# MLP stages fused with their layernorm, ternary MLPs as three bf16 parts, expert rows scattered back: one change to a four-layer audio-tower kernel

## The chip, the cores and the metric

The kernel is one program on one core of a Trainium2 chip. The metric is device time in microseconds (us) of that core, from the first instruction to the last. Three runs before the change took 2725.31, 2729.55 and 2731.16 us; the median, 2729.55 us, is what the change is compared with.

## The reference

The input is 16 samples of 2 x 4096 values. A patch embedding makes 16 x 128 tokens of 256 channels, and then eight layers are added one after another to the residual `h`, each applied to the layernorm of `h`:

```
h = tok(x)
h = h + L0_attn(ln(h))    # MLLA block: convolutions, linear attention, and at its end  x + fc2(gelu(fc1(ln(x)*g + b)))
h = h + L0_ffn(ln(h))     # relu(x @ Q(W1).T + b1) @ Q(W2).T + b2
h = h + L1_attn(ln(h))    # gated sum over the tokens of a sample
h = h + L1_ffn(ln(h))     # layernorm(gelu(x @ Q(W_fc).T)) * w + b, then @ Q(W_proj).T
h = h + L2_attn(ln(h))    # softmax attention
h = h + L2_ffn(ln(h))     # causal attention, then a mixture of experts
h = h + L3_attn(ln(h))    # mamba with quantised linears
h = h + L3_ffn(ln(h))     # mixture of attention heads
Q(W) = clip(round(W / (mean|W| + eps)), -1, 1)        # ternary: -1, 0 or 1
```

`d = 256`, the hidden width of every MLP is 1024. The mixture of experts has 8 experts with 512 slots each (4096 slots for 2048 tokens), top 2 of 8 by a softmax gate; a token beyond an expert's slots is dropped there. For each expert `gelu(rows @ W1 + b1) @ W2 + b2` is computed on its 512 rows; each row times its gate is added to its token. All inputs and outputs are float32.

## The kernel before

Activations lie with channels on the partitions: a tensor is [128, 2, 2048] (two chunks `c` of 128 channels, 2048 tokens), and tokens are worked in NG = 4 groups of G = 512. `h`, `x`, `a`, `b`, `c`, `d` are such tensors, `hid` holds 8 x 512 hidden values per partition for one group. PSUM has eight banks `ps[0]` to `ps[7]` of 512 float32 each.

The program is a chain of `Stage` blocks. A stage opens its semaphores, gives each engine its own instruction list, and ends at a barrier of all engines; at its start GpSimd clears the semaphores of the stage before it (L56), and only then does its own work of the stage. So nothing of one stage runs beside the next.

What the change touches, in order of the program:

- `layernorm` (L149 to L232), one stage: for all four groups GpSimd adds the two chunks (L183), TensorE multiplies with a constant averaging matrix (L171), VectorE subtracts the mean (L213), ScalarE squares (L193), TensorE averages the squares (L175), ScalarE takes Ln and Exp(-0.5 ..) (L197, L199; one table that holds both is loaded by hand at the stage's start, L187), VectorE scales (L219) and, with a bias, adds it (L225). The queue of SyncE brings the layer's weights at the same time (L161).
- `mlp` (L302 to L340), one stage, used for the MLLA block's MLP (Gelu) and for the bitnet MLP (Relu). For each group: eight up products of two 128x128x512 float32 matmuls (L313) into four banks in turn, the activation on ScalarE (L330), then eight times two down matmuls (L320), and VectorE adds the result to the residual (L514, L515, L746). TensorE does all up products of a group, then all down products.
- `ternary` (L703 to L736), one stage for each weight matrix: VectorE sums the absolute values (L717), TensorE averages over partitions (L736), VectorE compares twice (L729, L731) and writes the weights back as float32 -1, 0, 1. Nothing else runs in these stages.
- `absmean_ffn` (L787 to L893): layernorm, two `ternary` stages, then one stage: up products (L813), Gelu (L848), pairs of hidden chunks added on VectorE (L877), their mean (L822), centring (L884), squares (L861), their mean with eight matmuls (L830), Ln and Exp (L863, L865) without a table loaded by hand, scaling and bias on all eight hidden chunks (L887, L888), the down products (L838), and the residual (L893). TensorE's order is written out by hand, with the up products of the next group filling the waits of the present one.
- The mixture of experts (L1162 to L1480). `route` makes the top-2 choice and two tables of row numbers. GpSimd scatters the 2048 tokens twice (32 indirect DMAs of 128 rows of 1 KB, L1209) into `rows_in`, 4096 slots. `experts` runs the eight experts: SyncE brings an expert's rows (L1345) and weights, TensorE turns the rows (L1357), multiplies up (L1367), multiplies down (L1377, L1379), VectorE copies the result out of PSUM (L1425), ScalarE's queue stores it in slot order in `rows_out` (L1404). `combine` then gathers: GpSimd issues 32 indirect DMAs (L1452), one for each 128 tokens and choice, VectorE multiplies by the gates and adds (L1463, L1464), TensorE turns (L1477), VectorE adds to `h` (L1468).

## Time and profile before

| | us |
|---|---|
| median of three runs | 2729.55 |
| the profiled execution, whole | 2722.84 |
| its span, first to last instruction | 2721.1 |
| TensorE busy (75% of the span) | 2032.7 |
| VectorE busy (51%) | 1375.3 |
| ScalarE busy (43%) | 1171.1 |
| GpSimd busy (22%) | 608.3 |
| mean granted TensorE clock | 0.864 of full |

Busy time is the sum of the durations of an engine's instructions. Matmuls overlap in the array, so a busy TensorE isn't at its peak. Since the stages follow one another with a barrier between them, shares over the whole span say little: a change to one stage is read in the window of that stage. A matmul of float32 stands in the trace as two records, here called passes; a weight load (PEld) goes ahead of each. The granted clock is a share of 2.4 GHz; the levels seen are 1.0 and 0.5.

### The profile page before, as it was taken

The numbers are of one execution on the slowest core, as the hardware profiler recorded it, in microseconds if no ns is written. First come the engines' busy times: TensorE is split into PE (matmuls) and PEld (weight loads), VectorE is DVE, ScalarE is ACT, GpSimd is POOL, SyncE is SP. The second block draws the span as 40 slices with busy tenths as digits, with TensorE's granted clock in tenths as the row PEclk, the third lists the DMA queues.
The fourth block names the chain that finished last, engine by engine and source line by source line (L and its number), as shares of the span: only waits on it lengthen the run. The fifth ranks groups of instructions, "written<-read, shape, count | busy, mean of one in ns | idle before, by whom it ended". The sixth has DMA issues, their size and how long they took to land. (4 is left out here: it accounts for less than half of the span.)

```text
span 2721.1 us, 27760 instructions
## 1 busy us (share of the span) xinstructions
PE 2032.7 (75%) x7846; PEld 1094.0 (40%) x7870; DVE 1375.3 (51%) x2147; ACT 1171.1 (43%) x2797; POOL 608.3 (22%) x464
## 2 busy tenths in 40 slices
PE   5683997985798868786871899934366989987576
PEld 3251443432333434343441466612133555554255
DVE  4356112015444289627752000047876888887534
ACT  3562222143333348424740111114556777876323
POOL 1010000002000142133214000050004988881000
PEclk8896998997898989898995899955656999997787
DMA  2000000000000100000003222130003210200100
GB/s 90 0 0 0 0 31 0 0 16 31 0 0 16 62 1 1 16 0 0 1 1 117 77 93 93 47 94 0 0 3 62 62 33 30 62 1 1 64 16 32
DMA packets 28495, 78.62 MB, mean 29 GB/s; under 512 B 3551, under 2 KB 14312, under 8 KB 24696
## 3 DMA queue, kind: packets, MB, share of 16 engines
q1 hardware_dynamic: 20520, 62.94, 7.1%
q0 software_dynamic: 3072, 8.39, 1.1%
q10 hardware_dynamic: 4802, 6.02, 0.7%
q8 instruction: 53, 0.87, 0.1%
q14 instruction: 48, 0.39, 0.0%
HBM read 62.45 MB, written 14.89 MB: 28 GB/s over the span
## 5 line engine op out<-in xcount | busy, mean ns | idle before, releaser
L1837 PE MATMUL banks<-dbl,consts 128*128 128x512 f32 x512 | 242.6, 597 | 2.1 <-ACT a L1888 1.2
L1089 ACT ACTIVATE hid<-banks,neg 128x128 f32<-128x128 f32 x512 | 180.2, 380 | 140.2 <-DVE neg L1113 121.4
L1937 DVE TENSOR_TENSOR_SCAN hid<-banks,hid 128x1024 f32<-128x1024 f32 x86 | 196.5, 2285 | 20.6 <-ACT banks L1871 15.1
L1881 ACT ACTIVATE dbl<-banks,dbn 128x256 f32<-128x256 f32 x384 | 154.9, 478 | 83.7 <-PE banks L1828 83.7
L183 POOL TENSOR_TENSOR x<-h 128x512 f32<-128x512 f32 x32 | 39.5, 1266 | 621.4 <-POOLq L63 421.2
L1828 PE MATMUL banks<-consts,hid 128*128 128x128 f32 x688 | 100.0, 281 | 41.0 <-DVE hid L1937 23.4
L175 PE MATMUL banks<-hid,consts 128*128 128x512 f32 x240 | 113.6, 629 | 17.5 <-ACT hid L193 17.5
L187 ACT ACT_TABLE_LOAD x15 | 19.2, 1283 | 241.6 <-PEq L63 241.6
L313 PE MATMUL banks<-x,weights 128*128 x256 | 115.0, 608 | 10.4 <-ACTq L325 5.6
L1828 PEld LDWEIGHTS banks<-consts,hid 128*128 128x128 f32 x688 | 81.0, 143 | 94.7 <-DVE hid L1937 52.2
L1379 PE MATMUL banks<-w,hid 128*128 128x256 f32 x512 | 119.1, 386 | 0.0
L247 PE MATMUL banks<-x,weights 128*128 x224 | 105.3, 630 | 16.9 <-ACTq L253 15.4
L1367 PE MATMUL banks<-c,w 128*128 128x512 f32 x256 | 114.1, 604 | 1.4 <-DVE c L1418 1.4
L330 ACT ACTIVATE hid<-banks,vecs 128x512 f32<-128x512 f32 x64 | 44.0, 687 | 164.9 <-PE banks L313 164.9
L1837 PEld LDWEIGHTS banks<-dbl,consts 128*128 128x128 f32 x512 | 88.1, 192 | 66.0 <-issue 62.2
L1089 ACT ACTIVATION_READ_ACCUMULATOR hid<-banks,neg 128x1 f32 x512 | 112.1, 219 | 0.0
L320 PE MATMUL banks<-hid,weights 128*128 128x512 f32 x256 | 111.2, 592 | 0.0
L171 PE MATMUL banks<-x,consts 128*128 128x512 f32 x80 | 59.3, 902 | 61.1 <-POOL x L183 60.8
L1379 PEld LDWEIGHTS banks<-w,hid 128*128 128x128 f32 x512 | 94.6, 190 | 22.2 <-issue 10.6
L1113 DVE TENSOR_REDUCE neg<-banks 128x8 f32<-128x1024 f32 x64 | 78.4, 1225 | 47.1 <-PE banks L1036 31.8
L1922 POOL TENSOR_TENSOR hid<-inv,x 128x1024 f32<-128x1024 f32 x42 | 98.6, 2367 | 7.2 <-PE banks L1828 6.2
L1400 ACT ACTIVATE hid<-banks,vecs 128x512 f32<-128x512 f32 x64 | 44.0, 688 | 130.1 <-PE banks L1367 129.3
(418 smaller groups left out, 4294.0 us busy)
## 6 DMA issues: line engine op xcount, KB each, us to landing
w<-in_moe SPq DMA_DIRECT2D x16, 1024.0 KB
x<-b_rows SPq DMA_DIRECT2D x32, 256.0 KB, 3.2
weights<-in_L_ffn SPq DMA_DIRECT2D x1, 4104.0 KB, 12.6
weights<-in_L_ffn SPq DMA_DIRECT2D x2, 2048.0 KB, 7.7
rows_in<-c SPq DMA_DIRECT2D x2, 2048.0 KB, 9.5
c<-rows_in SPq DMA_DIRECT2D x8, 512.0 KB, 8.9
rows_out<-d ACTq DMA_DIRECT2D x8, 512.0 KB, 9.6
scale<-b_rows SPq DMA_DIRECT2D x16, 256.0 KB, 3.2
```

The costliest lines, as they stand in the source:

```text
L175: mm = nc.tensor.matmul(var[g], k.const("avg"), sq[:, g * CC + c], start=c == 0, stop=c == CC - 1)
L247: mm = nc.tensor.matmul(banks[m % nb][:], w[:, c, m * P:(m + 1) * P], groups(src[:, c], g), start=c == 0, stop=c == kc - 1)
L313: mm = nc.tensor.matmul(up[m % 4][:], w1[:, c, m * P:(m + 1) * P], groups(src[:, c], g), start=c == 0, stop=c == CC - 1)
L320: mm = nc.tensor.matmul(down[m][:], w2[:, h, m * P:(m + 1) * P], hid[:, h], start=h == 0, stop=h == hc - 1)
L1089: ins = nc.scalar.activation(e[:, c, h * N:(h + 1) * N], src[:, h], ACT.Exp, bias=neg[:, c, h:h + 1], accum_out=tot[:, c, h:h + 1])
L1367: mm = nc.tensor.matmul(ps[2 + m % 4], w1[u][:, c, m * P:(m + 1) * P], xT[u][:, c], start=c == 0, stop=c == CC - 1)
L1379: mm = nc.tensor.matmul(dst, hid[:, m, q * P:(q + 1) * P], w2[u][:, m], start=False, stop=m == HC - 1)
L1828: mm = nc.tensor.transpose(hT[a][:, o:o + P], H[i % NH][:, c, at:at + N], k.const("ident"))
L1837: mm = nc.tensor.matmul(yT[a], k.const("ident"), zT[i % 2][:, 2 * a:2 * a + 2].rearrange("p b m -> p (b m)"), start=n == 0, stop=n == ST - 1)
L1881: ins = nc.scalar.activation(zT[i % 2][:, b], hT[u][:, t * C:(t + 1) * C], ACT.Copy, scale=dbn[:, g * BG + b, ST + n:ST + n + 1])
L1922: v.tensor_tensor(H[i % NH], dx[q % NP], wide(b_wide[n]), ALU.mult).then_inc(s["input_ready"], 1)
L1937: v.tensor_tensor_scan(fold(h), fold(dA[i % 2]), fold(h), 0.0, ALU.mult, ALU.add).then_inc(s["scanned"], 1)
```

## The change

Everything below is new or rewritten; the attention stages, mamba and the last layer are as before.

1. `Norm` holds the steps of a layernorm for one group. `normed_mlp` is one stage that interleaves, for each group, the layernorm of the next group with the MLP of the present one. TensorE's order: for step n (8 steps per group) the up product n, then the down product n-8; the mean of the next group ahead of step 1, its variance ahead of step 3. Only two up banks instead of four; down results alternate between two pairs of banks; `ps[0]` and `ps[1]` are for the norm. Ln and Exp of one group run on ScalarE between activations, with no table loaded by hand.
2. Ternary weights are made one stage ahead, in bf16, by VectorE steps inside `normed_mlp`: the MLLA block's MLP makes those of the bitnet MLP, the bitnet MLP makes those of `absmean_ffn`. The raw weights come by a DMA of 2 MB at that stage's start. The `ternary` stages of these two layers are gone.
3. The two ternary MLPs multiply with bf16 weights and split the moving operand in three bf16 parts (high, middle, low): six bf16 matmuls where two float32 matmuls (four passes) were. Each of x and hidden is split by ScalarE (two copies to bf16) and VectorE (two subtractions).
4. `absmean_ffn` is one stage. The second layernorm's gain goes into the split, its scale is applied after the down product, its bias is multiplied into the weights once. Pairs of hidden chunks and pairs of squares are added on GpSimd; the mean and the variance of the hidden values take four matmuls each.
5. Experts: a row in `rows_in` has four more values (1040 bytes): where its token's place in the result is, both gates, and which expert is the token's first. VectorE works out gate and target from them (about nine small instructions for each expert, `aim`), multiplies by the gate on the way out of PSUM (four instructions instead of two), and GpSimd scatters the results, four indirect DMAs of 128 rows per expert, into `rows_back` in token order. `combine` reads 4 MB with four plain DMAs, adds the two halves, turns and adds to `h`. The loops of `experts` are unrolled. Both tables are cleared beforehand, 8.3 MB instead of 4 MB, during the attention stage.

The core of the diff:

```diff
+    def root(self, act, j):
+        scale = self.k.scale[:, j % 4]
+        act.wait_ge(self.s["var_ready"], j + 1)
+        self.nc.scalar.activation(scale, self.var_bank, ACT.Ln, bias=self.k.eps(self.eps)).then_inc(self.s["log_ready"], 1)
+        act.wait_ge(self.s["log_ready"], j + 1)
+        self.nc.scalar.activation(scale, scale, ACT.Exp, scale=-0.5).then_inc(self.s["scale_ready"], 1)
...
-def mlp(k, src, w1, w2, b1, act, finish, hc=8):
+def normed_mlp(k, src, w1, w2, b1, act, finish, gain=None, bias=None, split=False, coming=None, raw=None, turned=None, eps=None):
...
+                def raise_(n):
+                    g, m = n // HC, n % HC
+                    if n >= 2:
+                        pe.wait_ge(s["hidden_ready"], n - 1)
...
+                        for i in range(3 if split else 1):
+                            moving = xs[:, g % 2, i, c] if split else at(x, g)[:, c]
+                            mm = nc.tensor.matmul(up[n % 2], w1[:, c, m * P:(m + 1) * P], moving, start=c == 0 and i == 0,
+                                                  stop=c == CC - 1 and (i == 2 or not split))
...
+                norm.mean(pe, 0, at(x, 0)), norm.var(pe, 0)
+                for n in range(NSTEP + HC):
+                    g, m = n // HC, n % HC
+                    if g + 1 < NG and m == 1:
+                        norm.mean(pe, g + 1, at(x, g + 1))
+                    if g + 1 < NG and m == 3:
+                        norm.var(pe, g + 1)
+                    if n < NSTEP:
+                        raise_(n)
+                    if n >= HC:
+                        lower(n - HC)
...
+                for n in range(NSTEP + 2):     # ScalarE
+                    if n < NSTEP:
+                        hidden(n)
+                    if split and 0 <= n - 1 < NSTEP:
+                        high(n - 1)
+                    if split and 0 <= n - 2 < NSTEP:
+                        middle(n - 2)
+                    if g + 1 < NG:
+                        if m == 1:
+                            norm.square(a, g + 1, at(x, g + 1))
+                        if m == 3:
+                            norm.root(a, g + 1)
+                        if m == 4 and split:
+                            x_high(g + 1)
+                        if m == 5 and split:
+                            x_middle(g + 1)
...
-def absmean_ffn(k, w):
+def absmean_ffn(k):
...
+                for g in range(NG):            # TensorE
+                    for m in range(HC + 2):
+                        if g + 1 < NG and m < HC:
+                            raise_((g + 1) * HC + m)
+                        if m >= 2:
+                            lower(g * HC + m - 2)
+                        if g + 2 < NG and m == 3:
+                            norm_mean(g + 2)
+                        if g + 2 < NG and m == 6:
+                            norm_var(g + 2)
+                    if g + 1 < NG:
+                        hidden_mean(g + 1)
+                    hidden_var(g)
...
+                for g in range(NG):            # ScalarE
+                    if g + 1 < NG:
+                        hidden((g + 1) * HC), hidden((g + 1) * HC + 1)
+                    high(g * HC)
+                    for m in range(HC):
+                        if m + 1 < HC:
+                            high(g * HC + m + 1)
+                        middle(g * HC + m)
+                        if g + 1 < NG and m + 2 < HC:
+                            hidden((g + 1) * HC + m + 2)
+                        square(g * HC + m)
+                        if g + 2 < NG:
+                            if m == 1:
+                                norm.square(a, g + 2, at(x, g + 2))
+                            if m == 4:
+                                norm.root(a, g + 2)
...
+                    if g + 1 < NG:
+                        negative_mean(g + 1)
+                    deviation(g)
...
+                for e in range(EXPERTS):       # GpSimd, experts
+                    u = e % 2
+                    pool.wait_ge(s["aim_ready"], e + 1)
+                    for q in range(Q):
+                        pool.wait_ge(s["out_ready"], 2 * e + 1 + q // 2)
+                        nc.gpsimd.indirect_dma_start(out=rows_back, out_offset=bass.IndirectOffsetOnAxis(ap=dest[:, u, q:q + 1], axis=0),
+                                                     in_=yo[u][:, q], in_offset=None).then_inc(sent[u], 16)
...
-                for j in range(2):             # GpSimd, combine
-                    nc.gpsimd.indirect_dma_start(out=rows[:, b % R, j], out_offset=None, in_=rows_out,
-                                                 in_offset=bass.IndirectOffsetOnAxis(ap=from_row[:, j, b:b + 1], axis=0)).then_inc(got[b % R], 16)
+            for i in range(2):                 # SyncE; ScalarE's queue the same for y[1]
+                sp.dma_start(y[0][:, i * B // 2:(i + 1) * B // 2], table[0, :, i * B // 2:(i + 1) * B // 2]).then_inc(rows_sem[i], 16)
```

The comments that name an engine are put in here; the diff has none. `deviation` is Ln and Exp of the hidden variance, after the four matmuls of `hidden_var`; `negative_mean` copies the hidden mean to SBUF after `hidden_mean`. The stage of `normed_mlp` has 29 semaphores and that of `absmean_ffn` 34, where `mlp` had 6 and the old `absmean_ffn` stage 15.

## Rows read from the trace of the kernel before

**Rows 1.** Windows of whole stages: from:to us, length, busy of each engine, PEclk, DMA share, GB/s.

```profile
262.50:397.30 134.80, 124.08 (x280) 54.35 (x280) 24.80 (x40) 38.17 (x54) 4.93 (x4) 0.97 0.00 0
397.30:545.10 147.80, 126.78 (x284) 55.84 (x284) 28.40 (x36) 33.04 (x50) 4.93 (x4) 0.91 0.04 14
670.90:875.00 204.10, 173.71 (x380) 72.11 (x380) 94.58 (x148) 70.62 (x101) 4.94 (x4) 0.92 0.03 11
1770.00:1820.90 50.90, 11.01 (x32) 4.64 (x32) 19.68 (x49) 0.00 (x0) 31.32 (x32) 0.53 0.39 93
```

**Rows 2.** Windows of parts of them: MLLA's MLP, bitnet's layernorm, its ternary, absmean's third group, experts.

```profile
282.30:397.30 115.00, 111.51 (x256) 49.09 (x256) 11.19 (x16) 26.94 (x37) 0.00 (x0) 0.99 0.00 0
397.30:415.40 18.10, 13.32 (x24) 5.51 (x24) 10.17 (x16) 11.03 (x17) 4.93 (x4) 0.80 0.32 116
415.40:430.90 15.50, 1.17 (x4) 1.00 (x4) 12.59 (x12) 0.00 (x0) 0.00 (x0) 0.50 0.00 1
760.00:800.00 40.00, 38.41 (x89) 16.13 (x88) 17.69 (x31) 14.87 (x21) 0.00 (x0) 1.00 0.00 0
1546.00:1770.00 224.00, 222.04 (x779) 139.27 (x777) 17.61 (x21) 42.35 (x59) 0.00 (x0) 1.00 0.25 85
```

**Rows 3.** Timeline, TensorE: start, length, engine, line, x count; float32 passes, then bf16 weight loads.

```profile
515.61 13.90 PE L313 MATMUL banks<-x,weights 128*128 x32
...
1912.39 0.15 PEld L247 LDWEIGHTS banks<-hid,wt 128*128 128x128 bf16 x1 [0.28 <-issue]
...
1916.66 1.43 PEld L247 LDWEIGHTS banks<-hid,wt 128*128 128x128 bf16 x7 [0.28 <-issue]
```

**Rows 4.** Timeline of ScalarE in absmean: Ln and Exp between squares and Gelu.

```profile
737.96 1.28 ACT L863 ACT_TABLE_LOAD   x1
739.26 0.69 ACT L863 ACTIVATE scale<-banks,consts 128x512 f32<-128x512 f32 x1
739.96 1.28 ACT L865 ACT_TABLE_LOAD   x1
741.26 0.63 ACT L865 ACTIVATE scale<-scale 128x512 f32<-128x512 f32 x1
```

**Rows 5.** Groups by line: x count, busy us, mean ns of one, idle before, releaser.

```profile
L1548 ACT ACTIVATE x<-x,consts 128x1024 bf16<-128x1024 f32 (+1 forms) x24 | 24.1, 1002 | 2.1 <-DVE x L1592 1.4
...
L887 DVE SCALAR_TENSOR_TENSOR a<-scale,vecs,a 128x512 f32<-128x512 f32 x16 | 12.0, 747 | 21.1 <-ACT scale L865 21.1
...
L731 DVE SCALAR_TENSOR_TENSOR weights<-weights,gamma,neg 128x2048 f32<-128x2048 f32 x4 | 9.4, 2351 | 0.1
```

**Rows 6.** Timeline at a layernorm stage's start, the stage before it having 15 semaphores.

```profile
875.01 1.28 ACT L187 ACT_TABLE_LOAD   x1 [19.57 <-PEq L63]
...
876.32 4.93 POOL L183 TENSOR_TENSOR x<-h 128x512 f32<-128x512 f32 x4 [200.22 <-issue]
...
879.74 0.69 DVE L213 TENSOR_TENSOR x<-h,banks 128x512 f32<-128x512 f32 x1 [5.02 <-PE banks L171]
```

**Rows 7.** Timeline of VectorE in the gated sum, alone and beside GpSimd's L781.

```profile
639.58 0.68 DVE L772 TENSOR_TENSOR c<-b,c  x1
...
641.31 1.44 DVE L772 TENSOR_TENSOR c<-b,c  x1 [0.33 <-POOL a L781]
```

**Rows 8.** Timeline, TensorE, after a wait of 4.2 us in absmean.

```profile
856.88 16.51 PE L838 MATMUL banks<-a,weights 128*128 128x512 f32 x32 [4.22 <-DVE a L888]
```

**Rows 9.** Timeline of VectorE: the last copy of the last expert's result.

```profile
1769.43 0.69 DVE L1425 COPY d<-banks 128x512 f32<-128x512 f32 x1 [7.78 <-PE banks L1379]
```

**Rows 10.** DMA issues: out<-in, queue, x count, KB of one, median us to landing.

```profile
weights<-in_L_ffn SPq DMA_DIRECT2D x1, 4104.0 KB, 12.6
weights<-in_L_ffn SPq DMA_DIRECT2D x2, 2048.0 KB, 7.7
...
rows_in<-b,to_row POOLq DMA_INDIRECT x32, 2.4
```

**Rows 11.** Groups by line: the scatters into the slots.

```profile
L1209 POOL DMA_INDIRECT rows_in<-b,to_row x32 | 34.1, 1066 | 59.7 <-issue 59.7
```

More of the change, by code:

```diff
@@ L345, with _ @@
+            @s.block.gpsimd
+            def _(pool):
+                for g in range(NG):
+                    norm.pair(pool, g, at(src, g), at(x, g))
 WIN, KW = 22, 45
@@ L812, in make @@
                     for c in range(CC):
-                        mm = nc.tensor.matmul(up[m % 4], w1[:, c, m * P:(m + 1) * P], groups(x[:, c], g), start=c == 0, stop=c == CC - 1)
+                        for i in range(3):
+                            mm = nc.tensor.matmul(up[n % 2], w1[:, c, m * P:(m + 1) * P], xs[:, g % 2, i, c], start=c == 0 and i == 0,
+                                                  stop=c == CC - 1 and i == 2)
                     mm.then_inc(s["up_ready"], 1)
-            make(0, first), make(0, second)
@@ new lines, in lower @@
+                def lower(n):
+                    g, m = n // HC, n % HC
+                    if m == 0 and g >= 2:
+                        pe.wait_ge(s["finished"], CC * (g - 1))
+                    pe.wait_ge(s["low"], n + 1)
+                    for c in range(CC):
+                        for i in range(3):
+                            mm = nc.tensor.matmul(down(g, c), w2[:, m, c * P:(c + 1) * P], hs[i][:, m], start=m == 0 and i == 0,
+                                                  stop=m == HC - 1 and i == 2)
+                    mm.then_inc(s["consumed"], 1)
@@ new lines, in hidden_mean @@
+                def hidden_mean(g):
+                    last = min(g + 2, NG)
+                    pe.wait_ge(s["centred"], CC * last)
+                    if g:
+                        pe.wait_ge(s["minus_ready"], g)
+                    for i in range(4):
+                        pe.wait_ge(s["hidden_paired"], 4 * g + i + 1)
+                        mm = nc.tensor.matmul(norm.mean_bank, k.const("avg"), pairs[:, i], start=i == 0, stop=i == 3)
+                    mm.then_inc(s["hidden_mean"], 1)
@@ L1159 @@
 SLOTS = EXPERTS * CAP
+ROW = C + 4
 def moe_block(k, w):
@@ L1335, in _, with combine @@
+def combine(k, rows_back):
+    nc, ps, h = k.nc, k.ps, k.h
+    y = [ap[:].rearrange("p c t -> p (c t)").rearrange("p (b n) -> p b n", n=C) for ap in (k.b, k.c)]
+    table = rows_back[0:2 * T].rearrange("(j p b) n -> j p b n", j=2, b=B)
+    with Stage(k, "rows_in0", "rows_in1", "summed", "turned", "added") as s:
+        rows_sem = (s["rows_in0"], s["rows_in1"])
         @s.block.sync
         def _(sp):
-            rows = lambda e: rows_in[e * CAP:(e + 1) * CAP] if isinstance(e, int) else rows_in[bass.ts(e, CAP)]
```

855 lines of the change are left out of this document (580 added, 275 removed).

## The prediction

> **What bounds the kernel now.** The page's busy line and its row of granted clock come first, but they average over stages that never overlap; so I read windows next, first of the whole stages that change, then of their parts. The reader is to see four places. The MLLA block's norm and MLP take 134.8 us, bitnet's 147.8, absmean's 204.1, the gathering after the experts 50.9 [rows 1]. In the MLPs TensorE is the bound: 111.5 of 115.0 us busy, and 38.4 of 40.0 in a steady group of absmean, at full clock [rows 2]. The layernorm and ternary stages in front are a chain across engines: TensorE is busy 1.2 of 15.5 us in ternary and nothing runs beside VectorE [rows 2]. The experts are TensorE's too, 222.0 of 224.0 us [rows 2]. The gathering is GpSimd's: 31.3 us busy for 32 issues, the rest of the 50.9 the gaps between them and the ends [rows 1].
>
> **Prices.** A float32 pass of 512 columns takes 0.43 us at full clock (13.90 for 32). A bf16 matmul of that width has its weight load 0.43 us behind the last one at half clock (0.15 and 0.28), and 0.215 at full clock (7 loads in 1.43) [rows 3]. So four passes, 1.72 us, become six bf16 matmuls, 1.29 us. On ScalarE one instruction of 512 is 0.69 us from PSUM with a bias, 0.63 from SBUF, and Ln followed by Exp without a table set by hand costs two loads of 1.28 [rows 4]; 1024 wide to bf16 it is 1.00 [rows 5]. VectorE: 0.68 for a sum of two in SBUF [rows 7], 0.75 with a factor as well [rows 5].
>
> **MLLA norm and MLP: +3.** To the first up product: from GpSimd's first pair to the first centring 3.4 us [rows 6], centring and the last square 2.0, variance 2.0, Ln, load, Exp 2.6, scale and bias 2.5, with 0.3 of clearing 12.8 us. Then TensorE has what it had, 111.5 busy [rows 2], and the norms of three groups with six passes each, 7.7. In group 0 no down products fill the wait for ScalarE: between the activations of step 3 and 4 lie three loads, Ln and Exp, 5.2 us, TensorE has two up products to go on with, 3.4, and with the activation itself it waits some 3. The end is 3. Sum 138, against 134.8. Later roots cost nothing: two steps of four products, 6.9 us, cover 5.2. The ternary work on VectorE is six instructions of 2048 columns, at most 2.35 us each [rows 5], all beside TensorE; on the path they would be 14.
>
> **Bitnet: -21.6.** The ternary stages go, but the start is longer. GpSimd clears 29 semaphores: from the table load to GpSimd's start it was 1.31 us for 15, 0.087 each [rows 6], so 2.5. Then 3.4 + 2.0 + 2.0 + 2.6 + 1.3 (no bias) and four steps of splitting x (1.0 + 1.3 + 1.0 + 1.3): the first up product starts 18.4 us in. Group 0 is ScalarE's: 8 x (0.69 + 0.63 + 0.63 + gaps 0.09) = 16.3, squares 1.3, root 3.9, x copies 2.0, and some 2 for VectorE's two weight sums, 4.6 us in one piece, in which the remainders wait: 25.5. Groups 1 and 2 are TensorE's: 96 x 0.215 + 6 x 0.43 = 23.2, while ScalarE has 23.5; two engines so close stall each other by 1.5: 24.7 each. Group 3 has 20.6, the down products that remain 10.3, the end 2. Sum 18.4 + 25.5 + 49.4 + 20.6 + 10.3 + 2.0 = 126.2, against 147.8. For less than nothing: if ScalarE's copies overlap (0.57 apart) group 0 loses 1; if every step waits 0.2 more, 6.4 are added.
>
> **Absmean: -11.** TensorE's group falls from 38.4 [rows 2] to 96 x 0.215 + 22 x 0.43 = 30.1, but it is no longer the bound. ScalarE per step: Gelu 0.60, high, middle, square 0.63 each, gaps: 2.6. The first up product starts at 17 (as in bitnet, but three semaphores to clear; square and centring of group 1 come between), the eight Gelus with one root between them end at 33, the hidden mean is there at 36. The cycle from the last middle part of one group to that of the next: low part 0.7, down product 1.3, hidden mean 3.4 and latency 0.3 (5.7); negative mean 0.6 beside hidden variance 3.4 (9.1); Ln, load, Exp 2.6, Gelu load 1.3, two Gelus 1.2, high, high, middle 1.9 (16.2); then 17.0 for seven steps. That is 33.2. A group with a norm to be made adds squares 1.2, root and Gelu load 5.2, x copies 2.0, and waits of 2.7 and 1.5, since the mean and variance stand on TensorE behind down products of the same step that ScalarE's parts have yet to feed: 12.7. Without Gelus it is 26.8. So the last middle parts end at 41.2 + 17.0 + 12.7 = 70.9, + 45.9 = 116.8, + 33.2 = 150.0, + 26.8 = 176.8, and low, down, variance, root and result add 11.3: 188. GpSimd's eight pairs per group, 1.24 each (four in 4.93) [rows 6], meet VectorE's sums: beside GpSimd the same sum took 1.44 instead of 0.68 [rows 7]. All of it on the path would be 4 x 8 x 0.76 = 24, none of it 0; VectorE has 2.1 us work in 2.6, so I take 5. 193 against 204.1.
>
> **Small ones.** The next stages begin with GpSimd clearing: gated sum 29 instead of 6, +2.0, and L2 attention 34 instead of 15, +1.7 [rows 6]. The scatter into slots stays 32 issues [rows 11]; rows of 1040 bytes are in no row of before: I take 0, as the 1 KB rows; the other end is each issue's busy time once more, +34, the lower end 0, as no issue goes. The 8.3 MB of clearing have the attention stage to land in. Experts: 0, TensorE's work is as before [rows 2]; aim is nine instructions of about 0.2 and the two more copies less than 1 us in a stretch of 31.9 per expert.
>
> **Gathering: -24.6.** The last result leaves PSUM at 1769.4 + 0.8 [rows 9]. GpSimd has two scatters left, 1.07 busy each [rows 11] and a short gap, and the last lands 2.4 after its issue [rows 10]: 1775. Four plain DMAs of 1 MB: 2 MB landed in 7.7 us, 4 MB in 12.6 [rows 10], so the first half is there at 1783 and the second at 1788. For each of four groups a sum over 1024, 1.3, eight turns, 2.7 (32 were 11.0 busy [rows 1]), and two additions, 1.4, partly overlapped: done at 1796.3, against the end of the old window, 1820.9. If the scatters wait or the reads take twice as long, 5 to 13 of this are lost.
>
> **Sum.** 3.2 - 21.6 - 11.1 + 2.0 + 1.7 - 24.6 = -50.4, against the profiled execution's own 2722.84 us: 2672.4. That one was 6.7 under the median of the three runs, so 2679 for the median.
>
> **A rule on table loads.** In rows 4 Ln starts 0.02 us after its load ends, so I price a switch 1.28. The Trainium skill (page "ScalarE: Activation LUTs", section "What ACT_TABLE_LOAD costs") puts a drain of about 1.38 us on top, 2.66 in all; by that the 33 loads counted under rival A below add an estimated 46 us, 2725. The rows are against it.
>
> **Rivals.** A: table switches cost more than the rows show, by 1.3 us each, the length of another load. Counted in program order bitnet has 8, absmean 22, MLLA's group 0 has 3: 33 x 1.3 = 43, 2722, no change to measure. For it: no row shows a switch between waits on other engines. Against: rows 4. Chance 5%. B: ScalarE and VectorE hand over slower than I take it and the lock with GpSimd counts whole: absmean gains nothing, bitnet half: 2679 + 11 + 11 = 2701. For it rows 7; against, the slack of 0.5 us in each step. 17%. C, slower: the split stages run at the low clock. TensorE waits 5 us between groups of absmean; after 4.2 us of waiting 32 passes took 16.51 instead of 13.90 [rows 8], and the ternary stage stood at 0.50 [rows 2]. At the low level the bf16 steps double: bitnet 18.4 + 26 + 2 x 46.5 + 41.3 + 20.6 + 2 = 201, absmean some 260, together +142: 2821. It is slower than before from about a third of the two stages at that level on. Against: a TensorE at half speed would be busy all the time, and in all busy windows of before it had 0.98 to 1.00 [rows 2]. 7%. D: the 1040-byte rows double the scatter's issue: 2713. 5%. The forecast has 66%, its own range 2655 to 2697 (what the handing over and the lock leave open).
>
> **How the numbers follow.** A change of 0.2%, 5.5 us, can be told from none. Faster: the forecast, B and D, 88%; the same: A, with half of its spread, 4%; slower: C and the rest, 8%. The range for eight in ten goes from 2650 to 2718.
>
> **What would show it.** Bitnet's stage near 126 us with ScalarE the busier in its first group; absmean near 193 with ScalarE busy some 30 of each 33 to 46 us and TensorE waiting for it at group ends; a last gather window of 26 us without indirect reads; GpSimd's first pair some 2.5 us after the table load behind each fused stage; L863's kind of pair, Ln and Exp, each with one load. Wrong if the granted clock in the fused stages is under 0.8, if a gap follows each load, or if indirect DMAs take longer than 0.96 us each.

## The result and the profile after

The changed kernel takes 2736.87 us, the median of 15 runs (2733.39 to 2738.96); the kernel before, run beside it, 2726.19 (2719.57 to 2734.29). The ratio is 1.0037, with a 95% interval of 1.0026 to 1.0047: slower by 0.4%, where 2679 and "faster" had been forecast. The profiled execution has a span of 2736.9 us, that of before 2721.1.

The two executions can be laid side by side by stage, because each block opens with GpSimd's pair sums of its norm. From one such first pair to the next, in us (the last column runs to the end of the span):

| | start | MLLA norm+MLP | bitnet | gated sum | absmean | attention | experts | rest |
|---|---|---|---|---|---|---|---|---|
| before | 262.8 | 135.0 | 147.8 | 125.6 | 205.2 | 244.5 | 700.8 | 899.5 |
| after | 265.3 | **164.6** | 127.7 | 126.4 | **228.2** | 244.8 | 674.1 | 905.9 |

Bitnet and the experts gained 46.8 us, about as worked out; MLLA and absmean lost 52.6, where 8 of gain had been forecast. The rest of the 15.8 lies in stages whose code is unchanged: 2.5 ahead of the first changed one, 6.4 behind the last, 1.1 in the gated sum and the attention.

The windows of after that answer to [rows 1] (from:to us, length, busy time of TensorE, weight loads, VectorE, ScalarE and GpSimd with counts, granted clock, DMA share, GB/s), each up to the next stage's first instruction:

```profile
264.80:427.50 162.70, 142.10 (x306) 60.68 (x306) 50.40 (x72) 55.32 (x75) 9.87 (x8) 0.91 0.04 13
427.50:557.00 129.50, 100.72 (x401) 42.74 (x410) 77.09 (x104) 82.92 (x129) 4.92 (x4) 0.91 0.05 18
683.30:909.50 226.20, 149.49 (x479) 58.74 (x488) 111.63 (x143) 123.76 (x184) 53.71 (x36) 0.86 0.00 0
1803.30:1830.60 27.30, 6.74 (x32) 5.70 (x32) 9.88 (x13) 0.00 (x0) 1.92 (x2) 0.62 0.41 164
```

In the first row GpSimd has eight pair sums where [rows 1] has four: there are two norms in this window. The timeline of after says the same (start, length, engine, line, operation, in brackets what ended the wait before it):

```profile
265.26 4.93 POOL L183 TENSOR_TENSOR x<-a 128x512 f32<-128x512 f32 x4 [61.13 <-SPq L63]
285.05 4.93 POOL L253 TENSOR_TENSOR x<-a 128x512 f32<-128x512 f32 x4 [14.86 <-POOLq L63]
```

L183 is the old `layernorm`, L253 the norm inside `normed_mlp`; both write x from a. The change replaced the call of `mlp` and left the call of `layernorm` ahead of it, whose result nothing reads.

In absmean's window no engine comes near to being the bound: TensorE is busy 149.5 of 226.2 us, ScalarE 123.8. The view of waits of after, 683 to 912 us, ordered by the total, tells who waits for whom (engine, tile and line that wait, then engine, tile and line that they wait for: us in all, times, longest):

```profile
PE banks L1114 <- DVE c L1274: 53.3, 20, 6.5
...
DVE rest L1270 <- ACT b L1192: 31.9, 11, 7.2
ACT minus L1185 <- PE banks L1126: 29.8, 4, 9.8
...
ACT a L1181 <- PE banks L1103: 15.6, 10, 3.1
...
ACT hid L1181 <- PE banks L1103: 13.2, 8, 3.5
ACT scale L282 <- PE banks L276: 10.8, 3, 4.7
...
ACT rstd L1204 <- PE banks L1136: 9.0, 4, 4.4
```

This is a ring: TensorE's down product (L1114) waits for VectorE's low part, this for ScalarE's parts, and ScalarE for the next up product (L1103), the hidden mean (L1126) and the norm's variance (L276) of TensorE, which stand in its program behind the waiting down product. One turn of it in the timeline of after:

```profile
784.94 0.59 PE L1114 MATMUL banks<-b,tern 128*128 128x512 bf16 x2 [2.87 <-DVE c L1274]
...
786.40 2.77 PE L1103 MATMUL banks<-d,tern 128*128 128x512 bf16 x6
...
789.21 0.60 ACT L1181 ACTIVATE hid<-banks 128x512 f32<-128x512 f32 x1 [3.48 <-PE banks L1103]
...
799.96 0.61 PE L1114 MATMUL banks<-b,tern 128*128 128x512 bf16 x2
800.06 0.60 ACT L1181 ACTIVATE hid<-banks 128x512 f32<-128x512 f32 x1 [3.28 <-PE banks L1103]
```

TensorE waits 2.87 us for the low part, makes the down product, and only then the up product for which the Gelu has waited 3.48. The up product itself takes 2.77 us for six bf16 passes, 0.43 apart, which is the half clock of [rows 3]; most of the other groups of six took 1.46. Not every wait ends that way: behind one of 3.15 us (down product at 729.72) five passes of the next up product took 1.24, which is the full clock.

The experts' end, timeline of after:

```profile
1802.62 0.88 DVE L1912 TENSOR_SCALAR d<-banks,gate 128x256 f32<-128x256 f32 x2 [7.67 <-PE banks L1857]
...
1805.04 0.96 POOL L1928 DMA_INDIRECT rows_back<-d,dest  x1 [0.30 <-issue]
1810.57 0.81 SPq L1945 DMA_DIRECT2D b<-rows_back  x2
...
1818.83 2.36 DVE L1958 TENSOR_TENSOR b<-b,c 128x1024 f32<-128x1024 f32 x2 [15.34 <-DMA c<-rows_back]
...
1829.08 1.29 DVE L1965 TENSOR_TENSOR h<-h,banks 128x512 f32<-128x512 f32 x2 [0.86 <-PE banks L1983]
```

From the last copy out of PSUM to the next stage it is 28.0 us here and was 51.5 ([rows 9] to the end of the last window of [rows 1]).

### The profile page after: what moved, and what is told of

It is laid out like the page before. It is cut to its first block and busy times, and to the rows that moved or that the text cites. A ratio compares the mean times of both kernels' runs of the same rounds, so it can differ in the third digit from the quotient of the medians.

```text
span 2736.9 us, 27995 instructions
## 1 busy us (share of the span) xinstructions
PE 2006.8 (73%) x8088; PEld 1080.4 (39%) x8130; DVE 1465.6 (54%) x2286; ACT 1286.4 (47%) x2978; POOL 661.9 (24%) x500
## 5 line engine op out<-in xcount | busy, mean ns | idle before, releaser
L312 PE MATMUL banks<-x,weights 128*128 x224 | 105.8, 633 | 17.0 <-ACTq L318 15.5
L1846 PE MATMUL banks<-a,w 128*128 128x512 f32 x256 | 113.1, 600 | 1.3 <-DVE a L1887 1.3
L175 PE MATMUL banks<-hid,consts 128*128 128x512 f32 x208 | 99.5, 635 | 17.5 <-ACT hid L193 17.5
L1590 DVE TENSOR_REDUCE neg<-banks 128x8 f32<-128x1024 f32 x64 | 78.4, 1225 | 47.5 <-PE banks L1513 32.3
L2443 DVE TENSOR_TENSOR_SCAN weights<-banks,weights 128x1024 f32<-128x1024 f32 x42 | 96.0, 2286 | 9.6 <-ACT banks L2377 9.6
L183 POOL TENSOR_TENSOR x<-h 128x512 f32<-128x512 f32 x24 | 29.6, 1264 | 285.5 <-issue 162.6
L171 PE MATMUL banks<-x,consts 128*128 128x512 f32 x64 | 49.0, 937 | 59.8 <-POOL x L183 59.8
L1887 DVE COPY a<-banks 128x1024 f32<-128x1024 f32 x8 | 9.8, 1225 | 149.5 <-PE banks L1835 149.5
L1928 POOL DMA_INDIRECT rows_back<-d,dest x32 | 30.7, 960 | 240.8 <-DVE d L1912 235.9
## 6 DMA issues: line engine op xcount, KB each, us to landing
weights<-in_L_ffn SPq DMA_DIRECT2D x1, 4104.0 KB, 12.5
```

Of the source, the lines that this page charges most:

```text
L171: nc.tensor.matmul(mean[g], k.const("avg"), groups(dst[:, 0], g), start=True, stop=True).then_inc(s["mean_ready"], 1)
L175: mm = nc.tensor.matmul(var[g], k.const("avg"), sq[:, g * CC + c], start=c == 0, stop=c == CC - 1)
L312: mm = nc.tensor.matmul(banks[m % nb][:], w[:, c, m * P:(m + 1) * P], groups(src[:, c], g), start=c == 0, stop=c == kc - 1)
L1590: nc.vector.tensor_reduce(neg[:, c], score_banks(c), AX.X, ALU.max, negate=True).then_inc(s["max_ready"], 1)
L1846: mm = nc.tensor.matmul(ps[2 + m % 4], w1[e % 2][:, c, m * P:(m + 1) * P], xT[e % 2][:, c], start=c == 0, stop=c == CC - 1)
L2443: v.tensor_tensor_scan(fold(h), fold(dA[i % 2]), fold(h), 0.0, ALU.mult, ALU.add).then_inc(s["scanned"], 1)
```

## The experiments

Ratios are to the kernel before, measured beside each (95% interval in brackets); the changed kernel has 1.0037. Stage times run from first pair to first pair, as above. Behind the same code they repeat to 0.1 us, in executions on different chips too: MLLA 144.0, bitnet 128.0 and the gated sum 126.1 in each of e1, e5, e6, e8, e10 and e12. So a stage's own change can be read more sharply than the total. Where the code ahead differs, an unedited stage shifts: MLLA's by 0.8 us, absmean's by 1.6 (195.7 in e5, 194.1 in e9), the gated sum's by up to 6.

**e1, the leftover layernorm.** Theory: it costs what it lasts.

```diff
-        layernorm(k, a, x, gain=k.vec("L0_attn_norm2_g"), bias=k.vec("L0_attn_norm2_b"))
```

> The changed kernel without the old layernorm call of MLLA's second norm, whose result normed_mlp overwrites. Theory: the stage stands whole on the path, 19.6 us between its table load and the next stage's start in the trace, so the time falls by 19.6, less 0.1 for semaphores, to 2717. Rival: the stage only keeps TensorE at its level for what follows; without it the fused stage starts slower and gives back some 3 to 10 us, so 2720 to 2727.

2715.81 us, 0.9953 (0.9938 to 0.9968). MLLA's stage went from 164.6 to 144.0 us and nothing else moved by more than 1.3. From the old norm's first pair to the fused norm's it had been 19.8 us; these are gone, and 0.8 more. The rival, which had part of them given back, is out.

**e2, absmean as before.** `absmean_ffn` of the kernel before with its own layer, the ternary work for it taken out of bitnet's stage.

> The changed kernel with absmean as it was before (layernorm, two ternary stages, one float32 stage, weights loaded by its own layer), and bitnet's stage without the work of turning absmean's weights. Theory: absmean's fused stage is itself slower, 226.2 against 204.1 us in the profiles, and bitnet's group 0 loses the two weight sums (2 to 4 us), clearing before L2 attention 1.7: 25 to 28 less than the changed kernel, 2710. Rival: that absmean is 22 us slower is a matter of the granted clock in that one execution (0.86); then the old one is worth 11 us less at most in the wrong direction: no change or slower than the changed kernel, 2737 to 2750.

2696.76 us, 0.9893 (0.9874 to 0.9911): 40 less than the changed kernel, more than either side said. Absmean 203.0 instead of 228.2 (25.2), bitnet 125.6 instead of 127.7 (2.1, the work on absmean's weights): these are the theory's 25 to 28. The other 16 of the profiled executions lie in stages without an edit, 6.1 of them in the gated sum, which took 120.3 instead of 126.4. Its 50 us of dense products tell why; windows of e2, then of e1, from 20 us behind the stage's first pair:

```profile
572.95:622.95 50.00, 45.82 (x107) 19.77 (x105) 3.48 (x6) 25.93 (x41) 0.00 (x0) 1.00 0.00 0
```

```profile
556.50:606.50 50.00, 46.96 (x100) 20.27 (x99) 0.00 (x0) 22.05 (x33) 0.00 (x0) 0.91 0.00 0
```

With clock 1.00 TensorE had 107 passes done, with 0.91 only 100; before had 0.91 and 125.6 us. Chance between executions doesn't decide it: in the six that have the same code up to its end it was 126.1 each time. It goes with the code ahead; how, the runs do not explain.

**e3, the experts' change alone.** The kernel before with the scattered rows and the new combine, norms and MLPs as before.

> The kernel before with the change of the expert block alone (rows with their gates scattered, rows_back, combine); the norms and MLPs as before. Theory: the gathering's 23.5 us are gained whole: 2703. Rival: part is given back behind it, as the unchanged stages from L3 on took 6 us more in the changed kernel's profile: 2709.

2701.17 us, 0.9904 (0.9885 to 0.9922): 25.9 less than before, and the stage went from 700.8 to 675.9. The gain is whole, nothing is given back: the rest took 900.2 us (899.5 before).

**e4, one table load for Ln and Exp.**

```diff
+        self.nc.scalar.preload_act_table_set("natural_log_exp_and_others")
         self.nc.scalar.activation(scale, self.var_bank, ACT.Ln, bias=self.k.eps(self.eps)).then_inc(...)
```

The same line goes ahead of the Ln of `deviation`.

> The changed kernel with one table load by hand for the set that holds Ln and Exp, ahead of each Ln in the fused stages, in place of one load before Ln and one before Exp. 16 loads of 1.28 us go from ScalarE: 4 in MLLA, 4 in bitnet, 8 in absmean. Theory A (ScalarE's own time is on the path in absmean and in group 0 of the two others): absmean 8 x 1.28, MLLA 1 x 1.28, bitnet 2 x 1.28: 14 less, 2723. Theory B (in-order waits of TensorE set absmean's pace and ScalarE waits anyway): under 5 less, 2732 to 2737.

2732.93 us, 1.0017 (1.0005 to 1.0029), 4 less than changed. The trace has 12 loads less, not the 16 expected: MLLA 8 for 10, bitnet 4 for 8, absmean 14 for 20, as the set was already in place at the first Ln of MLLA and of absmean. MLLA gained 2.3, bitnet 1.5, absmean nothing (229.5), though six loads, 7.7 us of ScalarE's time, are gone from it. They lie in absmean's waits: theory B holds there, so the pace is set elsewhere.

**e5, the order on TensorE in absmean.** On e1 (the leftover layernorm is gone here and in e6 to e8 and e10 to e12 as well). The same instructions, moved in three ways: each down product one step later, the norm's mean and variance ahead of the down product of their step, and the hidden mean ahead of the last three down products:

```diff
-                    for m in range(HC + 2):
+                    for m in range(HC + 3):
                         if g + 1 < NG and m < HC:
                             raise_((g + 1) * HC + m)
-                        if m >= 2:
-                            if g == 1 and m == 2:
-                                pe.wait_ge(s["bias_step"], 5)
-                            lower(g * HC + m - 2)
                         if g + 2 < NG and m == 3:
                             norm_mean(g + 2)
                         if g + 2 < NG and m == 6:
                             norm_var(g + 2)
-                    if g + 1 < NG:
-                        hidden_mean(g + 1)
+                        if g + 1 < NG and m == HC:
+                            hidden_mean(g + 1)
+                        if m >= 3:
+                            if g == 1 and m == 3:
+                                pe.wait_ge(s["bias_step"], 5)
+                            lower(g * HC + m - 3)
```

> Experiment e1 with another order on TensorE in absmean alone: each down product one step later (behind up product m+3 instead of m+2), the norm's mean and variance ahead of the down product of their step, and the hidden mean ahead of the last three down products. No instruction more or less. Theory (the in-order waits of TensorE set absmean's pace: Gelu waited 3.48, 3.28 us for an up product that stood behind a down product whose low part was not there yet, the hidden mean 8.49): some 8 us per group with an up product to come, 24 in all: 2692. Rival (ScalarE's and VectorE's own time and the lock with GpSimd set the pace): under 5 less, 2711 to 2716.

2682.47 us, 0.9837 (0.9822 to 0.9852): 33 less than e1, more than the theory asked. Absmean fell from 228.2 to 195.7. Its waits, in e5, 661 to 857 us:

```profile
ACT rstd L1203 <- PE banks L1135: 23.5, 4, 7.0
PE banks L1113 <- DVE c L1273: 21.9, 13, 6.1
...
ACT hid L1180 <- PE banks L1102: 6.0, 5, 2.8
...
ACT minus L1184 <- PE banks L1125: 4.9, 3, 3.3
...
ACT a L1180 <- PE banks L1102: 4.1, 4, 2.4
ACT scale L282 <- PE banks L276: 3.3, 1, 3.3
```

Gelu's waits fell from 28.8 to 10.1 us, the hidden mean's from 29.8 to 4.9, the norm variance's from 10.8 to 3.3, and TensorE's for the low parts from 53.3 to 21.9. Part of it came back in another place: ScalarE's waits ahead of the final Ln rose from 9.0 to 23.5. The three moves were made together, so what each is worth isn't shown. The whole stage by window of after, then of e5:

```profile
683.93:912.14 228.21, 149.49 (x479) 58.74 (x488) 111.53 (x142) 125.05 (x185) 53.70 (x36) 0.85 0.01 2
```

```profile
661.67:857.40 195.73, 140.12 (x478) 57.01 (x488) 112.72 (x142) 124.29 (x185) 54.95 (x36) 0.88 0.01 2
```

ScalarE, VectorE and GpSimd have the same work, within 1.3 us; TensorE has 9.4 us less for the same passes, fewer of them at the low level.

**e6 and e12, GpSimd's pair sums of hidden values and squares left out of absmean.** GpSimd keeps the four pair sums of the norm. TensorE sums eight hidden chunks and eight squares instead of four pairs each; e6 with the old order (on e1), e12 with the new one (on e5).

```diff
-                    for i in range(4):
-                        pe.wait_ge(s["hidden_paired"], 4 * g + i + 1)
-                        mm = nc.tensor.matmul(norm.mean_bank, k.const("avg"), pairs[:, i], start=i == 0, stop=i == 3)
+                    for i in range(HC):
+                        pe.wait_ge(s["hidden_ready"], HC * g + i + 1)
+                        mm = nc.tensor.matmul(norm.mean_bank, k.const("avg"), hid[g % 2][:, i], start=i == 0, stop=i == HC - 1)
```

> Experiment e1 with GpSimd's pair sums of hidden and squares left out in absmean: TensorE sums all eight over the partitions instead of four pairs, 8 float32 passes more per group (0.43 us each, 13.8 in all). Theory of the lock (VectorE's remainders took 1.25 to 1.75 us beside GpSimd instead of 0.68 to 0.75, and a Gelu or a low part waited for them): 10 less in spite of the passes, 2706. Rival (those delays are covered, TensorE's longer chain at each group's end is on the path): 5 to 10 more, 2721 to 2726.

> Experiment e5 with absmean's pair sums left out of GpSimd and eight passes instead of four on TensorE, as in e6. Theory of the lock (VectorE beside GpSimd is on the path once TensorE's order is mended): the time falls, by up to 5: 2678. Rival (the longer sums on TensorE at the turns, 2 x 4 passes of 0.43 per group, are on the path, the lock is covered): 5 to 14 more, 2688 to 2696.

e6: 2719.22, 0.9971 (0.9960 to 0.9981), absmean 237.6, 9.4 more than e1: the stage moved as the rival said, the total by 3.4 only. e12: 2679.47, 0.9833 (0.9819 to 0.9846), absmean 197.2, 1.5 more than e5: neither side's size. VectorE is slower beside GpSimd; VectorE's low parts by line, in after, then in e6:

```profile
L1274 DVE TENSOR_TENSOR c<-rest,b 128x512 bf16<-128x512 f32 x32 | 30.3, 949 | 0.1
```

```profile
L1272 DVE TENSOR_TENSOR c<-rest,b 128x512 bf16<-128x512 f32 x32 | 21.9, 685 | 0.3 <-ACT b L1195 0.2
```

Over the whole stage VectorE is busy 111.5 us beside GpSimd and 93.6 without: 18 us. The stage did not fall by them, since TensorE's longer sums came in their place: in e6 the extra passes cost 9.4 net, in e12 they and the 18 us all but cancel. The two were not taken apart further. The passes kept TensorE busy for 24.0 us more in e6 (173.5 for 149.5) and 20.2 in e12 (160.3 for 140.1), taken here as the most that they can have cost; by that the lock's own price on the path is somewhere from 0 to 14.6 us with the old order and from 0 to 18 with the new one. The Trainium skill (page "SBUF — State Buffer", section "SBUF: two separate sides") has the rule: a VectorE operation with two inputs in SBUF and a GpSimd operation that reads SBUF exclude each other for a whole instruction. The trace agrees: the 1.75 us that some low parts took is their own 0.68 and most of a pair sum of 1.27.

**e7, bitnet fused in float32.** `split=False`, and the ternary weights kept as float32.

> Experiment e1 with bitnet's fused stage in float32: the ternary weights are kept as float32, no parts are made, each product is one float32 pass again. It tells the splitting from the fusing. Theory: bitnet's gain comes from both: fused alone TensorE needs 111.5 + 7.7 and a start of 12.8, as MLLA's fused stage, 141 to 145 us instead of the 128.0 from GpSimd's first pair to the next stage's: 14 more, 2730. Rival: the splitting gives nothing, since TensorE stands at half clock where it waits for parts: no change, 2716.

2722.26 us, 0.9985 (0.9975 to 0.9996). Bitnet 139.7 instead of 128.0 (split) and 147.8 (before): fusing brings 8.1, splitting 11.7. The total lost 6.4 only, since the gated sum behind it took 121.3 instead of 126.1, faster behind other code as in e2. So the theory holds in the stage (11.7 for 14 expected), while the total lies between the two expectations.

**e8, TensorE kept busy.** Four bf16 passes more, into the free up bank, ahead of five of eight down products in absmean:

```diff
+                        for i in range(4):
+                            nc.tensor.matmul(up[up_n % 2], w1[:, 0, 0:P], xs[:, (g + 1) % 2, 0, 0], start=True, stop=True)
                     pe.wait_ge(s["low"], n + 1)
```

> Experiment e1 with four more bf16 products of 512 columns into the free up bank ahead of five of the eight down products of each group but the last in absmean, while TensorE waits for the low part; their results are overwritten. Theory of the clock (TensorE waits, falls to the low level, where six bf16 products take 2.6 instead of 1.3 us, and the waits grow by that): the granted clock of absmean rises from 0.86 to over 0.95 and 8 to 15 us are gained: 2704. Rival (the order of the waits, not the clock): the clock rises and the time stays or grows by up to 5, as the products are sometimes in the way: 2716 to 2721.

2707.63 us, 0.9933 (0.9920 to 0.9947): 8 less than e1, with 60 passes more. Absmean 221.4, 6.8 less. The stage's window:

```profile
663.29:884.65 221.36, 153.92 (x537) 62.05 (x548) 111.76 (x142) 125.02 (x185) 54.52 (x36) 0.88 0.01 2
```

TensorE was busy 153.9 us; less the 60 passes at 0.215 that is an estimated 141.0 for the work that had taken 149.5. So the low level behind waits is part of the loss, a fifth of what the order is worth; the granted clock rose from 0.85 to 0.88 only, not over 0.95 as the theory had it.

**e9, MLLA with its norm apart.** On e5, the old layernorm stays and `normed_mlp` makes none of its own (`own=False` leaves out its pair, mean, centring, square, variance, root and scale); the ternary work stays inside.

> Experiment e5 (absmean's TensorE order changed), but in MLLA the old layernorm stage stays and it is normed_mlp that makes no norm of its own; the ternary work stays in it. Theory (making the norm inside a stage in which TensorE is the bound adds a start of some 16 us at half clock, 16 passes and waits for the root in group 0; 144.0 us against 134.95 before): 19.8 + 115 to 117 = 136, 8 less than e5: 2674. Rival (it is the ternary work on VectorE and its load beside it that made MLLA's stage longer): no change, 2682.

2663.11 us, 0.9773 (0.9755 to 0.9790): 19 less than e5, where the theory had 8. MLLA took 136.6 instead of 144.0 us, so making the norm inside the stage costs 7.3 more than making it ahead; the ternary work beside TensorE is within the 1.7 above before's 134.95, the longer clearing ahead of the next stage with it. The rival is out. The profiled executions differ by 12.4 us, of which 1.6 lie in absmean, 0.8 in the gated sum and 3.1 behind the experts, all without an edit. The other 7 are spread between executions: the profiled one of e5 lies 4.1 under its median, that of e9 2.9 above its own, and e9's five runs go from 2658.79 to 2670.00.

**e10, the turn between groups of absmean.** On e5, two up products of the group after next ahead of the hidden variance, and Ln and Exp inside the next group.

```diff
+                        if m == 0 and g:
+                            deviation(g - 1)
                         square(g * HC + m)
...
-                    deviation(g)
```

> Experiment e5 and in absmean the turn from group to group undone as well: the first two up products of the group after next go ahead of the hidden variance on TensorE, and ScalarE makes Ln and Exp of a group behind its next group's first five instructions instead of at the group's end, where it waited 6.97 us for the variance. No instruction more or less. Theory (ScalarE is idle at each turn, its in-order wait for the variance is on the path): 6 to 8 us at each of three turns: 2661. Rival (the wait is only moved into the group, since squares need the variance to be done before they are overwritten): under 5 less, 2678 to 2682.

2677.07 us, 0.9825 (0.9811 to 0.9838), absmean 193.5, 2.2 less than e5 behind the same code: the rival's size. The Gelus now wait where Ln had waited, for the up products behind three down products (timeline of e10):

```profile
728.95 0.58 ACT L1188 ACTIVATE minus<-banks 128x512 f32<-128x512 f32 x1
735.39 0.60 ACT L1184 ACTIVATE hid<-banks 128x512 f32<-128x512 f32 x1 [5.86 <-PE banks L1102]
```

**e11, the table load with the mended order.** e5 and e4's edit.

> Experiment e5 with one table load for Ln and Exp together in the fused stages, as in e4. Theory (with the order mended ScalarE's own time is on the path, so the loads count): the 3.8 us of MLLA and bitnet seen in e4 and 5 to 8 in absmean: 2672. Rival (absmean's roots still fall into waits): 4 less, 2678.

2672.22 us, 0.9811 (0.9798 to 0.9824). 10 less than e5, the theory's number, but not by its terms: of the profiled executions absmean has 193.0, 2.7 less, bitnet 0.7, MLLA 0.4, and the gated sum, without an edit, 2.2; 4 of the 10 are again that e5's profiled execution was 4.1 under its median. Nor are absmean's 2.7 all the loads': without this edit it took 194.1 in e9. Of the 7.7 us of loads saved there between none and 2.7 us counts (e13 below has 0.4), so with the new order too ScalarE's own time isn't on the path throughout.

**e13 and e14, together.** e13: the order of e5, e9 and e4's edit. e14: also e10, with the two early up products set between the last down products.

> The changed kernel with three edits at once: absmean's TensorE order of e5, MLLA's norm in its own stage as in e9, and one table load for Ln and Exp as in e11. Theory: the gains add, as they lie in different stages or on different engines: e9's 2663 less the 2.7 in absmean and 0.8 in bitnet of e11: 2659. Rival: most of e11's 10 us is real everywhere: 2653.

> Experiment e13 with the turn of groups as in e10, but with the two early up products set between the last down products right behind the hidden mean; in e10 they stood behind all of these and their Gelus waited 5.86 us. Theory (that wait is the rest of the turn's price): 2 us of e10 and up to 4 at each of two turns: 10 less than e13, 2649. Rival (the hidden variance, which stands behind them, becomes late instead, and with it the squares): 2 less, as e10.

e13: 2664.79, 0.9778 (0.9765 to 0.9792), 6 to 12 above both expectations: the gains did not add. Against e9 the one table load brought 1.1 us in bitnet and 0.4 in absmean (193.7 for 194.1). e14: 2662.44, 0.9766 (0.9753 to 0.9779), 2 less than e13, the rival's size, with absmean at 190.2, 3.5 less. Both are over 2% faster than before and 2.6 and 2.7% faster than the changed kernel; by their intervals neither can be told from e9. The table by stage:

| | start | MLLA | bitnet | gated sum | absmean | attention | experts | rest |
|---|---|---|---|---|---|---|---|---|
| e5 | 263.6 | 144.0 | 128.0 | 126.1 | 195.7 | 241.5 | 671.9 | 905.7 |
| e9 | 264.1 | 136.6 | 128.1 | 125.3 | 194.1 | 241.2 | 672.1 | 902.6 |
| e14 | 262.3 | 136.6 | 127.0 | 122.9 | 190.2 | 241.5 | 675.3 | 905.6 |

## Why the prediction was wrong, step by step

**MLLA, +3 forecast, +27.9 measured.** The step that failed first is what the change does: the prediction counted one norm, as if the old one had gone with the call of `mlp`. It had not; that is 19.6 us of the windows (264.8 to 284.4), and e1 shows that they go with the call. A line that stands unchanged between two hunks had not been read as part of the change. The second step, the fused stage: 138 forecast, 143.1 measured in the same bounds. The first up product came 12.3 us behind GpSimd's first pair (12.5 worked out), and the wait of group 0 for the root was 3.29 us (some 3 worked out). But passes behind these two waits ran at the low level; timeline of after:

```profile
297.35 3.78 PE L458 MATMUL banks<-x,weights 128*128 128x512 f32 x4 [3.68 <-DVE x L297]
...
307.14 5.31 PE L458 MATMUL banks<-x,weights 128*128 128x512 f32 x12
...
315.74 8.42 PE L458 MATMUL banks<-x,weights 128*128 128x512 f32 x12 [3.29 <-ACT hid L499]
```

Twelve passes without a wait ahead took 5.31 us, as [rows 3] have it, and 8.42 behind the wait for the root; the first four took 3.78 instead of 1.72. The forecast had all at full clock; these 3.1 and 2.1 are the 5.1 that were missed. The forecast's own +3 said that the fused norm gains nothing here; it costs more, as it adds a start at the low level (clock 0.50 up to the first up product) and passes to the engine that has no room: 7.3 us against the norm made ahead (e9).

**Bitnet, -21.6 forecast, -18.3 measured.** Right in mechanism and nearly in size. The first up product came at 19.9 us for 18.4, group 0 took 24.3 for 25.5, groups 1 and 2 26.3 and 24.4 for 24.7 each, the rest 34.6 for 32.9. e7 shows that of what the stage gained three fifths is the splitting, two fifths the fusing.

**Absmean, -11 forecast, +22.1 measured: the term that lost the forecast.** The sum walked along ScalarE, instruction by instruction, and gave TensorE's order only two waits, 2.7 and 1.5 us, in the two groups with a norm to be made. This is the step that failed. From one negative mean to the next (L1185, at 722.71, 772.57, 829.28 and 872.71) it took 49.9, 56.7 and 43.4 us; the forecast, its hidden means 5.7 behind the last middle parts, had 40.6, 45.9 and 33.2. Ahead of the first it had 36 for 39.4, behind the last 32.3 for 36.8; with the 5 for the lock these are the 33.2 us missed. What it left out: each up product for the next group is behind a down product of this one, which waits for a low part that ScalarE and VectorE are still at. A Gelu thus follows a middle part by the low part, a down product and an up product, 0.7 + 1.3 + 1.3 us at full clock, while ScalarE has but 2.6 us of work in a step; and behind some of the waits TensorE is at the low level, where its share doubles. With the order of e5 ScalarE's waits for the up products and the hidden mean fall from 58.6 to 15.0 us, and the stage takes 195.7, 194.1 in the prediction's bounds, against 193 forecast. That the total now meets the forecast is in part luck. From the stage's start to its end by negative means it is 39.6, 29.8, 44.2, 39.6 and 40.9 us, where 36, 40.6, 45.9, 33.2 and 32.3 had been worked out (the lock's 5 apart); moving the hidden mean forward explains some of it, not the 6.4 of the fourth. ScalarE still waits 23.5 us ahead of the final Ln, and taking 7.7 us of loads from it gave at most 2.7 (e11, e13). So the runs show that TensorE's order was worth 32.5 us of the 33.2 missed, not that the ScalarE sum is right term by term once the order is another. The 5 us taken for the lock was within what e6 and e12 leave open.

**Small ones.** Clearing: from the table load to GpSimd's first pair it took 2.1 us at the gated sum, where before had 0.4 (+1.7, forecast +2.0), and 2.4 for 1.3 at the attention (+1.1, forecast +1.7). The 32 issues of 1040-byte rows took 34.1 us in all, 1066 ns in the mean, as those of [rows 11]: rival D is out. The experts' stage without its gathering took 646.1 us for 649.3.

**Gathering, -24.6 forecast, -23.5 measured.** Nearly right in size, with one term left out. The last scatter landed 2.4 us behind its issue (1805.04), as worked out, but the reads were issued 5.5 us behind it (1810.57): they belong to the next stage, and between the landing and their issue lies the turn of the stages, 3.1 us, which the forecast did not count. The first reads came in after 8.3 us, not 7.7, and the turns and sums overlapped better than assumed: 11.8 us from there to the end, not 13. e3 shows the gain whole, 25.9 in the total and 24.9 in the stage.

**The rivals.** A (table switches): 31 of the 33 switches counted are there (bitnet 8, absmean 20 for 22, MLLA's group 0 three); they cost 1.28 each and no more; an Exp follows its load by 0.02 us in after too:

```profile
808.73 1.28 ACT L284 ACT_TABLE_LOAD   x1
810.03 0.63 ACT L284 ACTIVATE scale<-scale 128x512 f32<-128x512 f32 x1
```

The Trainium skill (page "ScalarE: Activation LUTs", section "What ACT_TABLE_LOAD costs") would have a drain of about 1.38 us there; these rows have none. And e4 shows that in absmean they were not on the path at all. That the 2722 of this rival and the 2725 of that rule lie nearer to 2736.87 than the forecast does is chance. B (slower handing over, absmean gains nothing, 17%) was nearest in place, but its mechanism was VectorE's pace and the lock, and e6 and e12 leave these 14.6 us at most with the old order, while the order gave 32.5. C (low clock) had the direction and the wrong weight: in bitnet the clock was 1.00 from the second group on, in absmean 0.85 where C needed about 0.5, and keeping TensorE busy gave 6.8 (e8). The in-order wait of TensorE was named in the forecast as a detail of the two groups with a norm and should have been the rival on the slow side.

**What stays open.** The stages behind the experts took 899.5 and 900.2 us where both MLPs were the old ones (before, e3), 902.4 with the old absmean alone (e2), and from 902.6 up to 908.6 in all the others. Their code is the same. The gated sum moved by 6 us, and repeated where the code ahead of it did. The forecast took unchanged stages as constant; for a change of 0.4% that is not good enough. Why the clock level falls as it does in them was not settled.

## What to carry to other kernels

Where several engines pass parts round in a ring, add up the program of each engine in its order, not of the busiest alone: an instruction that waits holds all that is queued behind it, and another order on TensorE (down products a step later, sums for the norms ahead of them) was worth 33 us without an instruction more or less. Count the turn between two stages as a term of its own. Read a diff for what it leaves standing as for what it changes, and fuse a norm into a stage only if the engine that bounds the stage has room for it.

## What was new about the hardware

- An unchanged stage can repeat to 0.1 us in different executions as long as the code ahead of it is the same (gated sum 126.1 in six of them) and shift by 6 us when it is not (120.3 to 126.4, granted clock 1.00 to 0.91 in its dense products).
- 60 passes whose results are overwritten made a stage 6.8 us faster (e8): fewer of its other passes ran at the low level, where six take 2.77 us against 1.46.
- The last scatter landed 2.4 us behind its issue, but the reads of the next stage were issued 5.5 us behind it: 3.1 us went at the turn of the stages.
- A table load by hand ahead of each Ln took away 12 loads where 16 had been counted, since the set was already in place at the first Ln of two stages (e4).
